# Two transfers issued by ACT, a norm by products with ones, and one wide rank-bias product per stage

## The chip, the core and the metric

The kernel runs on one core of a Trainium2 chip. The metric is the device time of one execution in microseconds. Each time comes from several executions of the compiled program; the median is given with the lowest and highest. One more execution runs under the profiler, and every row shown here comes from that one.

## The reference

The input x is 2 x 1024 x 256 in fp32, with one conditioning row of 256 values per batch entry. Two layers are added to it one after the other.

```python
# layer 0
c = (ada - mean(ada)) / sqrt(var(ada) + 1e-5) * ln_gamma + ln_beta      # 2 x 256
h = gelu(c @ W1 + bias1)                                               # exact gelu
a1, b1, a2, b2 = split(h @ W2 + bias2, 4)                              # each 2 x 256 x 8
mid = gelu(x @ base_down + (x @ a2) @ b2.T)
x = x + (x + mid @ base_up.T + (mid @ b1) @ a1.T)
# layer 1
gate_in = [mean over all rows, mean without middle third, mean without first third]
scores = softmax((gate_in @ gate_w + gate_b) * (1 + scale) + shift)    # scale, shift from silu(cond)
weights = top 2 of 4 experts, normalised; experts 1 and 2 skip a third of the rows each
x = x + sum over the chosen experts of weight * mask * (gelu(x @ ew1 + eb1) @ ew2 + eb2)
      + gelu(x @ sw1 + sb1) @ sw2 + sb2                                # shared expert, 256 -> 1024 -> 256
```

## The kernel before

The data lie transposed: channels on the 128 partitions, rows of x along the free axis, in four blocks of 512 rows (two per batch entry). The work has three phases.

**The start.** The low-rank parts of layer 0 are not applied to x. They are multiplied out and added to the base matrices, so that PE needs one "effective" matrix per batch entry and stage (stage 0 is down, stage 1 is up). For this, the small parameters `par` come first; the two conditioning rows are normed on DVE from a copy of them that stands on every partition (lines 420 to 437); the hidden product with W1 (line 734) is followed on ACT by a gelu; its result is spread into `h_diag` on DVE (line 443). Then the chunks of W2, 1 MB each, are multiplied with `h_diag`: `rank_side_a` takes two chunks and makes one factor, `rank_side_b` takes one chunk for each half of the other factor. Both start from a product with the bias rows (`rank_bias`, line 691), which opens the accumulation in PSUM. ACT copies the factors to SBUF (`rank_a`, `rank_b`), `fold` multiplies them, DVE adds the base matrix and splits the sum into a high and a low part (`effective`, lines 459 to 473). Each product of large tiles is made of three fp32r products of high and low parts (lines 680 to 682), which is where x_hi, x_lo, eff_hi and eff_lo come from: ACT rounds x to x_hi (line 328), DVE subtracts to get x_lo (line 477).

**Layer 0.** `mid_high` and `mid_low` make the products with x_hi and x_lo of a block, ACT applies the gelu, DVE splits the result, `mid_down` makes the second product. The rank products and folds of stage 1 stand between the products of stage 0 on PE's list.

**Layer 1.** Twelve visits (the shared expert on four blocks, then two chosen experts per batch entry on two blocks each) of four steps each. A step is twelve products up and twelve products down, of 512 columns. `result` adds each visit to x on DVE, in two pieces per tile, since the weight changes at a third of the rows. SP stores a tile when its last visit is done, and waits for all stores at the end.

**What sets the order.** Each engine has a hand-written list, and semaphores are the only link. `spin(n)` on PE issues n fp32 products of ones with ones into a bank that is read by nobody. An fp32 product stands in the trace as two matmuls. PSUM has eight banks: four in `up_ps`, four in `down_ps`; the two rank factors use `down_ps` banks 0 and 1, the folds banks 2 and 3. All loads are issued by SP, in the order of lines 232 to 261; ACT has only its table loads ahead of the norm's square root.

## Time and profile before

| what | us |
|---|---|
| timed runs: median (lowest to highest) | 317.04 (316.89 to 320.97), 3 runs |
| the profiled execution, its own time | 316.55 |
| its span in the profile | 314.8 |
| PE busy in the span | 309.4 (98%) |
| DVE, ACT busy in the span | 173.2, 112.5 |
| first matmul, first product of 512 columns, start of the last DVE step pair | 2.01, 21.27, 311.45 |
| DMA: moved, mean over the span | 24.46 MB, 78 GB/s |

The times of rows count from the start of the span, which is 1.75 us shorter than the execution's own time. PE is the engine with nearly no idle time; idle time of the others costs nothing unless PE waits for it. A matmul is pipelined, its end is modelled, and its row can reach into the next one: the start of the next row tells the pace better than the duration. The filler products of `spin` count as busy.

### The profile page before, as it was taken

How to read it: one execution, taken by the hardware profiler on the slowest of the kernel's cores; microseconds unless marked ns; L12 is line 12 of the kernel's file. 1: busy time of each engine (PE TensorE's matmuls, PEld its weight loads, DVE VectorE, ACT ScalarE, POOL GpSimd, SP SyncE). 2: the span in 40 equal slices, each digit the busy share in tenths (PEclk: the TensorE clock that was granted, in tenths of full speed). 3: DMA queues.
4: the chain of work that ended last, by engine and by line, in shares of the span. 5: the costliest groups of instructions: out<-in, count | busy, mean ns of one | idle time of the engine just before them, and what ended most of it. 6: DMA issues, size and time to landing. Idle time of an engine off the chain costs nothing.

```text
span 314.8 us, 3894 instructions
## 1 busy us (share of the span) xinstructions
PE 309.4 (98%) x1554; PEld 254.5 (81%) x1554; DVE 173.2 (55%) x268; ACT 112.5 (36%) x180; POOL 1.4 (0%) x22
## 2 busy tenths in 40 slices
PE   7999999999999999999999999999999999999995
PEld 6787878888888888888888888888888888888884
DVE  2067699968666626448253665355482544433442
ACT  4334687451334322353313433222533122221310
POOL 1000000000000000000000000000000000000000
PEclk9999999999999999999999999999999999999999
DMA  6999600003322400042200224010010000000101
GB/s 244 410 395 420 280 4 0 2 0 116 150 69 67 133 2 0 0 126 77 67 0 0 69 68 133 2 67 1 0 69 0 0 2 0 0 0 2 67 1 67
DMA packets 6370, 24.46 MB, mean 78 GB/s; under 512 B 712, under 2 KB 712, under 8 KB 5328
## 3 DMA queue, kind: packets, MB, share of 16 engines
q1 hardware_dynamic: 6352, 24.22, 21.1%
q8 instruction: 12, 0.20, 0.2%
q14 instruction: 6, 0.05, 0.0%
HBM read 22.12 MB, written 2.10 MB: 77 GB/s over the span
## 4 chain that ended last, share of the span: by engine, by line
PE 98%; POOL 0%; DVEq 0%; DVE 0%; issue 0%; POOLq 0%
PE down_ps L680 15%; PE down_ps L681 15%; PE down_ps L682 15%; PE up_ps L680 14%; PE up_ps L681 14%; PE up_ps L682 14%; PE up_ps L687 3%; PE down_ps L697 3%; PE up_ps L776 1%; PE up_ps L785 1%; PE down_ps L724 1%; PE up_ps L777 1%; PE down_ps L691 1%; PE up_ps L734 0%; PE up_ps L745 0%; DVEq L72 0%
## 5 line engine op out<-in xcount | busy, mean ns | idle before, releaser
L483 DVE CAST h_hi<-act_out 128x1024 fp32r<-128x1024 f32 x48 | 33.3, 694 | 111.7 <-ACT act_out L335 111.7
L335 ACT ACTIVATE act_out<-up_ps,bias_sel 128x512 f32<-128x512 f32 x64 | 44.1, 689 | 118.6 <-PE up_ps L682 118.6
L485 DVE TENSOR_TENSOR h_lo<-act_out,h_hi 128x1024 fp32r<-128x1024 f32 x48 | 58.8, 1226 | 1.6
L680 PE MATMUL up_ps<-x_hi,wa_lo 128*128 128x512 f32 x128 | 49.9, 390 | 0.0
L682 PE MATMUL up_ps<-x_lo,wa_hi 128*128 128x512 f32 x128 | 49.8, 389 | 0.0
L681 PE MATMUL up_ps<-x_hi,wa_hi 128*128 128x512 f32 x128 | 49.8, 389 | 0.0
L682 PE MATMUL down_ps<-h_lo,wa_hi 128*128 128x512 f32 x128 | 49.8, 389 | 0.0
L680 PE MATMUL down_ps<-h_hi,wa_lo 128*128 128x512 f32 x128 | 49.8, 389 | 0.0
L681 PE MATMUL down_ps<-h_hi,wa_hi 128*128 128x512 f32 x128 | 49.8, 389 | 0.0
L335 ACT ACTIVATE act_out<-up_ps,par 128x512 f32<-128x512 f32 x32 | 21.8, 688 | 46.2 <-PE up_ps L682 46.2
L680 PEld LDWEIGHTS up_ps<-x_hi,wa_lo 128*128 128x128 f32 x128 | 24.0, 188 | 5.0
L682 PEld LDWEIGHTS down_ps<-h_lo,wa_hi 128*128 128x128 f32 x128 | 24.0, 188 | 5.0
L682 PEld LDWEIGHTS up_ps<-x_lo,wa_hi 128*128 128x128 f32 x128 | 24.0, 188 | 5.0
L680 PEld LDWEIGHTS down_ps<-h_hi,wa_lo 128*128 128x128 f32 x128 | 24.0, 188 | 5.0
L681 PEld LDWEIGHTS down_ps<-h_hi,wa_hi 128*128 128x128 f32 x128 | 24.0, 188 | 4.9
L681 PEld LDWEIGHTS up_ps<-x_hi,wa_hi 128*128 128x128 f32 x128 | 24.0, 188 | 4.9
L680 PE MATMUL up_ps<-x_hi,wb_lo 128*128 128x512 f32 x64 | 24.9, 389 | 0.0
L681 PE MATMUL up_ps<-x_hi,wb_hi 128*128 128x512 f32 x64 | 24.9, 389 | 0.0
L682 PE MATMUL up_ps<-x_lo,wb_hi 128*128 128x512 f32 x64 | 24.9, 389 | 0.0
L680 PE MATMUL down_ps<-h_hi,wb_lo 128*128 128x512 f32 x64 | 24.9, 389 | 0.0
L681 PE MATMUL down_ps<-h_hi,wb_hi 128*128 128x512 f32 x64 | 24.9, 389 | 0.0
L682 PE MATMUL down_ps<-h_lo,wb_hi 128*128 128x512 f32 x64 | 24.9, 389 | 0.0
(126 smaller groups left out, 314.7 us busy)
## 6 DMA issues: line engine op xcount, KB each, us to landing
landing<-experts SPq DMA_DIRECT2D x20, 512.0 KB, 4.0
w<-w SPq DMA_DIRECT2D x8, 1024.0 KB, 15.2
x<-xT SPq DMA_DIRECT2D x4, 512.0 KB, 15.8
yT<-x SPq DMA_DIRECT2D x8, 256.0 KB, 2.0
par<-small SPq DMA_DIRECT2D x1, 313.0 KB, 2.8
w1s<-w SPq DMA_DIRECT2D x1, 256.0 KB, 3.3
base_w<-base SPq DMA_DIRECT2D x1, 256.0 KB, 8.5
w1s<-base SPq DMA_DIRECT2D x1, 256.0 KB, 21.7
```

Of the source, the lines that this page charges most:

```text
L335: a.activation(act_out[:, pair % 2, j, :], up_ps[:, 2 * (pair % 2) + j, :], func, **bias(j)).then_inc(s_gelu, 1)
L483: v.tensor_copy(hi, src).then_inc(s_hi, 1)
L485: v.tensor_tensor(lo, src, hi.bitcast(fp32), ALU.subtract).then_inc(s_split, 1)
L680: mm(dst, w_lo, v_hi, start=start, stop=False)
L681: mm(dst, w_hi, v_hi, start=False, stop=False)
L682: return mm(dst, w_hi, v_lo, start=False, stop=stop)
L687: mm(SPIN_PS, ones[:, :], ones[:, :], start=True, stop=True)
L691: mm((LRA_PS, LRB_PS)[side], auxs[:, 0:P], auxs[:, at:at + D], start=True, stop=True)
L697: return mm(dst[quad:quad + 32, :], h_diag[:, at:at + 32], rows_sb[:, part, :], start=False, stop=True, skip_group_check=True)
L724: last = mm(EFF_PS[b][:, at:at + P], lr_a[:, b, k * P:(k + 1) * P], lr_b[:, lh * P:(lh + 1) * P], start=True, stop=True)
L776: mm(dst, eff_lo[0][:, b, k, n], x_hi[:, blk, k, :], start=k == 0, stop=False)
L777: mm(dst, eff_hi[0][:, b, k, n], x_hi[:, blk, k, :], start=False, stop=False)
```

## The change

- The small parameters lose the copy of the conditioning rows on every partition (626 values per partition become 114). SP issues that load and then the first chunk of W2; the loads of W1 and of the bias rows are issued by ACT, ahead of its first table load.
- The norm: the mean comes from a PE product of ones with the conditioning columns, DVE subtracts it and squares, a second PE product with ones gives the sum of squares, and ACT takes the root straight from PSUM. The fillers ahead of the hidden product are 2, 1 and 4 instead of 10.
- The rank bias: one product of 512 columns per stage fills both factors of the stage, which now share a bank (bank 0 for stage 0, bank 1 for stage 1). Both stand behind the hidden product, so the two single bias products later on are gone. PE waits for ACT's copy of one factor before it writes the next into the same bank. Fillers behind the biases: 6 for 8, and 6 for 5 before side B.
- Stage 1 on PE: `mid_low(2)` ahead of side B's first half, `mid_high(3)` ahead of the fold. ACT: `rank_b(1, 0)` behind the gelu. DVE: `x_rest(3)` and `mid_split(2)` ahead of the first `effective` of stage 1.
- The end: `result` takes the later piece of a tile first, and the last tile is stored in two pieces, each as it is ready.

```diff
--- before.py
+++ after.py
...
 C_SBIAS = C_EBIAS + BIASES * E
-C_CROW = C_SBIAS + BIASES
-SMALLC = C_CROW + B * D
+SMALLC = C_SBIAS + BIASES
...
-        stats = sb("stats", [P, B, 6])
-        moments = sb("moments", [P, B, 2])
+        squares = sb("squares", [P, KT, B])
         rstd = sb("rstd", [P, B])
...
-        sb("pad", [P, 216])
+        sb("pad", [P, 232])
         x = sb("x", [P, BLOCKS, KT, N])
...
         down_ps = pb("down_ps", [P, 2 * KT, N])
+        MEAN_PS, VAR_PS = up_ps[:, 2, 0:B], up_ps[:, 2, B:2 * B]
         HC_PS = up_ps[:, 0, 0:KT * B]
         MOD_PS = up_ps[:, 1, 0:B * 2 * E]
-        LRA_PS, LRB_PS = down_ps[:, 0, 0:D], down_ps[:, 1, 0:D]
+        LRA_PS = [down_ps[:, stage, 0:D] for stage in range(2)]
+        LRB_PS = [down_ps[:, stage, D:2 * D] for stage in range(2)]
         EFF_PS = [down_ps[:, 2 + b, :] for b in range(B)]
...
         s_dve = sem("dve_step_done")
-        s_var = sem("variance_ready")
+        s_mean = sem("cond_mean_done")
+        s_square = sem("cond_squares_ready")
+        s_var = sem("cond_variance_done")
         s_std = sem("deviation_ready")
...
             sp.dma_start(par[:, :], small).then_inc(s_small, 16)
-            sp.dma_start(w1s[:, :, :], w1).then_inc(s_w1, 16)
-            sp.dma_start(auxs[:, :], aux).then_inc(s_aux, 16)
...
                     for k in range(KT):
-                        sp.wait_ge(s_evac, MID_TILES + n * KT + k + 1)
-                        sp.dma_start(out[:, blk, k, :], x[:, blk, k, :]).then_inc(s_out, 16)
-            sp.wait_ge(s_out, 16 * BLOCKS * KT)
+                        if n == len(VISITS) - 1 and k == KT - 1:
+                            for i, (_, lo, hi) in enumerate(reversed(PARTS[blk % HALVES])):
+                                sp.wait_ge(s_evac, MID_TILES + n * KT + KT + i)
+                                sp.dma_start(out[:, blk, k, lo:hi],
+                                             x[:, blk, k, lo:hi]).then_inc(s_out, 16)
+                        else:
+                            sp.wait_ge(s_evac, MID_TILES + n * KT + k + 1)
+                            sp.dma_start(out[:, blk, k, :], x[:, blk, k, :]).then_inc(s_out, 16)
+            sp.wait_ge(s_out, 16 * (BLOCKS * KT + 1))
...
             a = nc.scalar
+            act.dma_start(w1s[:, :, :], w1).then_inc(s_w1, 16)
+            act.dma_start(auxs[:, :], aux).then_inc(s_aux, 16)
             a.preload_act_table(ACT.Sqrt)
...
             act.wait_ge(s_var, 1)
-            a.activation(rstd[:, :], moments[:, :, 1], ACT.Sqrt, bias=eps[:, 0:1]).then_inc(s_std, 1)
+            a.activation(rstd[:, :], VAR_PS, ACT.Sqrt, bias=eps[:, 0:1],
+                         scale=1.0 / D).then_inc(s_std, 1)
             a.preload_act_table(ACT.Gelu)
...
                 for b in range(B):
-                    last = a.activation(lr_a[:, b, :], LRA_PS, ACT.Identity,
+                    last = a.activation(lr_a[:, b, :], LRA_PS[stage], ACT.Identity,
                                         scale=par[:, C_ROWS + b:C_ROWS + b + 1])
...
                 n = slice(lh * P, (lh + 1) * P)
-                a.activation(lr_b[:, n], LRB_PS[:, n], ACT.Identity).then_inc(s_lrb_sb, 1)
+                a.activation(lr_b[:, n], LRB_PS[stage][:, n], ACT.Identity).then_inc(s_lrb_sb, 1)
...
             rank_a(1)
-            rank_b(1, 0)
             x_half(3)
             gelu_pair(2, ACT.Gelu, no_bias)
+            rank_b(1, 0)
             rank_b(1, 1)
...
             dve.wait_ge(s_small, 16)
-            for b in range(B):
-                at = C_CROW + b * D
-                last = v.bn_stats(stats[:, b, :], par[:, at:at + D])
-            step(last)
-            for b in range(B):
-                last = v.bn_aggr(moments[:, b, :], stats[:, b, :])
-            last.then_inc(s_var, 1)
             cond = par[:, C_COND:C_COND + KT * B].rearrange("p (k b) -> p k b", k=KT)
-            dve.wait_ge(s_var, 1)
-            step(v.tensor_tensor(cnorm[:, :, :], cond, over_k(moments[:, :, 0]), ALU.subtract))
+            dve.wait_ge(s_mean, 1)
+            step(v.scalar_tensor_tensor(cnorm[:, :, :], over_k(MEAN_PS), -1.0 / D, cond, ALU.mult,
+                                        ALU.add))
+            v.tensor_tensor(squares[:, :, :], cnorm[:, :, :], cnorm[:, :, :],
+                            ALU.mult).then_inc(s_square, 1)
             step(v.tensor_tensor(cnorm[:, :, :], cnorm[:, :, :],
...
             mid_split(1)
+            x_rest(3, 0)
+            mid_split(2)
             effective(1, 0, 0)
-            x_rest(3, 0)
             effective(1, 0, 1)
-            mid_split(2)
             effective(1, 1, 0)
...
                         dve.wait_ge(s_dn, (n + 1) * PAIRS)
-                    for third, lo, hi in PARTS[h]:
+                    end = n == len(VISITS) - 1 and dt == KT - 1
+                    for third, lo, hi in reversed(PARTS[h]):
                         src = down_ps[:, (n % 2) * KT + dt, lo:hi]
...
                                 ALU.add)
-                    last.then_inc(s_evac, 1)
+                        if end:
+                            last.then_inc(s_evac, 1)
+                    if not end:
+                        last.then_inc(s_evac, 1)
...
-            def rank_bias(stage, side):
-                at = P + (2 * stage + side) * D
-                mm((LRA_PS, LRB_PS)[side], auxs[:, 0:P], auxs[:, at:at + D], start=True,
+            def rank_bias(stage):
+                at = P + 2 * stage * D
+                mm(down_ps[:, stage, :], auxs[:, 0:P], auxs[:, at:at + 2 * D], start=True,
                    stop=True)
...
                     for k in range(KT):
-                        last = rank_rows(LRA_PS, rows_sb, r, k, (r - 4 * c) * KT + k)
+                        last = rank_rows(LRA_PS[stage], rows_sb, r, k, (r - 4 * c) * KT + k)
                 if c == 1:
...
                 pe.wait_ge(s_w2[stage][2 + lh], 16)
+                pe.wait_ge(s_lra_sb, stage + 1)
+                if lh == 1:
+                    pe.wait_ge(s_lrb_sb, KT * stage + 1)
                 rows_sb = w2s[stage][:, 2 + lh, :].rearrange("p (g n) -> p g n", n=P)
...
                     for k in range(KT):
-                        last = rank_rows(LRB_PS[:, lh * P:(lh + 1) * P], rows_sb, r, k, r * KT + k)
+                        last = rank_rows(LRB_PS[stage][:, lh * P:(lh + 1) * P], rows_sb, r, k,
+                                         r * KT + k)
                 last.then_inc(s_lrb, 1)
...
             pe.wait_ge(s_const, 1)
-            spin(10)
+            spin(2)
+            pe.wait_ge(s_small, 16)
+            for k in range(KT):
+                at = C_COND + k * B
+                last = mm(MEAN_PS, ones[:, :], par[:, at:at + B], start=k == 0, stop=k == KT - 1)
+            last.then_inc(s_mean, 1)
+            spin(1)
+            pe.wait_ge(s_square, 1)
+            for k in range(KT):
+                last = mm(VAR_PS, ones[:, :], squares[:, k, :], start=k == 0, stop=k == KT - 1)
+            last.then_inc(s_var, 1)
+            spin(4)
             pe.wait_ge(s_w1, 16)
...
             pe.wait_ge(s_aux, 16)
-            rank_bias(0, 0)
-            rank_bias(0, 1)
-            spin(8)
+            rank_bias(0)
+            rank_bias(1)
+            spin(6)
             pe.wait_ge(s_diag, 1)
...
             rank_side_a(0, 1)
-            spin(5)
-            pe.wait_ge(s_lra_sb, 1)
-            rank_bias(1, 0)
+            spin(6)
             rank_side_b(0, 0)
...
             fold(0, 1, 1)
-            rank_bias(1, 1)
...
             rank_side_a(1, 1)
+            mid_low(2)
             rank_side_b(1, 0)
-            mid_low(2)
+            mid_high(3)
             pe.wait_ge(s_eff, B * KT)
...
             fold(1, 0, 1)
-            mid_high(3)
             rank_side_b(1, 1)
...
         everywhere(np.concatenate([a["L1_cond_gate_b"], a["L1_cond_time_b"]])), ebias,
-        vec(a["L1_cond_sb1"]), vec(a["L1_cond_sb2"]), everywhere(a["cond_1024"])], axis=1)
+        vec(a["L1_cond_sb1"]), vec(a["L1_cond_sb2"])], axis=1)
     w1 = rows(a["L0_cond_W1"]).reshape(P, KT, D)
...
```

Three places of the order, as the lists stand. The first is PE's list from the first filler to side A of stage 0; the names are those of the program (`up_ps` and `down_ps` are PSUM, `par` the small parameters, `w_0` the chunks of stage 0). Before:

```order
L687 MATMUL up_ps<-ones 128x128 [waits constants_set]
L687 MATMUL up_ps<-ones 128x128 x9
L734 MATMUL up_ps<-cnorm,w1s 128x2 [waits cond_normed,w1_loaded]
L734 MATMUL up_ps<-cnorm,w1s 128x2 x3
L691 MATMUL down_ps<-auxs 128x256 [waits rank_bias_loaded]
L691 MATMUL down_ps<-auxs 128x256
L687 MATMUL up_ps<-ones 128x128 x8
L697 MATMUL down_ps<-w_0,h_diag 32x256 [waits w2_00_loaded,diag_ready]
L697 MATMUL down_ps<-w_0,h_diag 32x256 x7
```

With the change:

```order
L696 MATMUL up_ps<-ones 128x128 [waits constants_set]
L696 MATMUL up_ps<-ones 128x128
L746 MATMUL up_ps<-par,ones 128x2 [waits small_loaded]
L746 MATMUL up_ps<-par,ones 128x2
L696 MATMUL up_ps<-ones 128x128
L751 MATMUL up_ps<-squares,ones 128x2 [waits cond_squares_ready]
L751 MATMUL up_ps<-squares,ones 128x2
L696 MATMUL up_ps<-ones 128x128 x4
L758 MATMUL up_ps<-cnorm,w1s 128x2 [waits cond_normed,w1_loaded]
L758 MATMUL up_ps<-cnorm,w1s 128x2 x3
L700 MATMUL down_ps<-auxs 128x512 [waits rank_bias_loaded]
L700 MATMUL down_ps<-auxs 128x512
```

Two products with ones now stand between the fillers, each with a wait of its own, and the bias products have twice the columns.

The second is PE's list in stage 1, from side A's second chunk to the first product behind the fold (`x_lo` rows are `mid_low(2)`, `x_hi` rows the start of `mid_high(3)`). Before:

```order
L697 MATMUL down_ps<-w_1,h_diag 32x256 [waits w2_11_loaded]
L697 MATMUL down_ps<-w_1,h_diag 32x256 x7
L697 MATMUL down_ps<-w_1,h_diag 32x128 [waits w2_12_loaded]
L697 MATMUL down_ps<-w_1,h_diag 32x128 x15
L785 MATMUL up_ps<-x_lo,eff_hi 128x512 [waits x_lo_ready]
L785 MATMUL up_ps<-x_lo,eff_hi 128x512 x3
L724 MATMUL down_ps<-lr_b,lr_a 128x128 [waits rank_b_copied,rank_a_copied,effective_ready]
L724 MATMUL down_ps<-lr_b,lr_a 128x128
L724 MATMUL down_ps<-lr_b,lr_a 128x128 [waits rank_b_copied,rank_a_copied]
L724 MATMUL down_ps<-lr_b,lr_a 128x128
L776 MATMUL up_ps<-x_hi,eff_lo 128x512 [waits gelu_done,effective_ready,x_hi_ready]
```

With the change:

```order
L706 MATMUL down_ps<-w_1,h_diag 32x256 [waits w2_11_loaded]
L706 MATMUL down_ps<-w_1,h_diag 32x256 x7
L806 MATMUL up_ps<-x_lo,eff_hi 128x512 [waits x_lo_ready]
L806 MATMUL up_ps<-x_lo,eff_hi 128x512 x3
L706 MATMUL down_ps<-w_1,h_diag 32x128 [waits rank_a_copied,w2_12_loaded]
L706 MATMUL down_ps<-w_1,h_diag 32x128 x15
L797 MATMUL up_ps<-x_hi,eff_lo 128x512 [waits gelu_done,effective_ready,x_hi_ready]
```

Side B's first half now waits for ACT's copy of side A (`rank_a_copied`), and `mid_low(2)` stands between the two; the fold has moved behind `mid_high(3)`.

The third is the head of SP's list, the issue of loads (`w_0` again the chunks). Before:

```order
L232 DMA par<-small 128x626
L233 DMA w1s<-w 128x512
L234 DMA auxs<-aux 8x1152
L237 DMA w_0<-w 128x2048 x2
L243 DMA base_w<-base 128x512
```

With the change:

```order
L234 DMA par<-small 128x114
L237 DMA w_0<-w 128x2048 x2
L243 DMA base_w<-base 128x512
L237 DMA w_0<-w 128x2048 x2
L240 DMA x<-xT 128x1024 x2
```

The loads of `w1s` and `auxs` have left SP's list; they are the first two rows of ACT's.

## Rows read from the trace of the kernel before

**Rows 1.** the page, part 1: busy us, share of the span, instructions

```profile
PE 309.4 (98%) x1554; PEld 254.5 (81%) x1554; DVE 173.2 (55%) x268; ACT 112.5 (36%) x180; POOL 1.4 (0%) x22
```

**Rows 2.** timeline of PE: start us, us, engine line op out<-in, count

```profile
2.01 4.03 PE L687 MATMUL up_ps<-ones 128*128 128x128 f32 x20 [2.01 <-POOL idx_down L293]
5.87 0.98 PE L734 MATMUL up_ps<-cnorm,w1s 128*128 128x2 f32 x8
6.78 1.12 PE L691 MATMUL down_ps<-auxs 8*128 8x256 f32 x4
7.84 2.05 PE L687 MATMUL up_ps<-ones 128*128 128x128 f32 x16
9.82 1.09 PE L697 MATMUL down_ps<-w,h_diag 128*32 128x256 f32 x16
10.84 0.62 PE L745 MATMUL up_ps<-mod_prod,ones 128*128 128x16 f32 x4
...
18.01 1.12 PE L697 MATMUL down_ps<-w,h_diag 128*32 128x128 f32 x32
...
20.64 0.69 PE L691 MATMUL down_ps<-auxs 8*128 8x256 f32 x2
21.27 0.50 PE L776 MATMUL up_ps<-x_hi,eff_lo 128*128 128x512 f32 x1
...
22.30 0.39 PE L776 MATMUL up_ps<-x_hi,eff_lo 128*128 128x512 f32 x1
...
23.21 1.07 PE L785 MATMUL up_ps<-x_lo,eff_hi 128*128 128x512 f32 x4
```

**Rows 3.** line L687 from 2 to 5.1 and 5.5 to 5.9: ns min/median/max

```profile
L687 PE MATMUL up_ps<-ones x14: 421/421/582, 2.0 to 4.9; 128*128 128x128 f32 x14
...
L687 PE MATMUL up_ps<-ones x5: 275/275/275, 5.3 to 5.8; 128*128 128x128 f32 x5
```

**Rows 4.** timelines of DVE and, last row, of ACT up to 6 us

```profile
3.58 0.75 DVE L423 BATCH_NORM_STATS2 stats<-par 128x6 f32<-128x256 f32 x2 [3.58 <-DMA par<-small]
...
5.32 0.16 DVE L435 TENSOR_TENSOR cnorm<-cnorm,rinv 128x4 f32<-128x4 f32 x1
5.52 0.16 DVE L436 TENSOR_TENSOR cnorm<-cnorm,par 128x4 f32<-128x4 f32 x1
...
4.72 0.30 ACT L302 ACTIVATE rstd<-moments,eps 128x2 f32<-128x2 f32 x1 [2.70 <-DVE moments L426]
```

**Rows 5.** timeline of SP, which issues the loads

```profile
0.74 0.39 SPq L232 DMA_DIRECT2D par<-small  x1
...
2.08 0.82 SPq L237 DMA_DIRECT2D w<-w  x2
...
4.04 1.14 SPq L237 DMA_DIRECT2D w<-w  x1
```

**Rows 6.** DMA issues, line by line: KB each, us to landing; last, from 4 to 5

```profile
par<-small SPq DMA_DIRECT2D x1, 313.0 KB, 2.8
...
w<-w SPq DMA_DIRECT2D x1, 1024.0 KB, 13.9
```

**Rows 7.** stretches: us, busy us of each engine, PEclk, DMA share, GB/s

```profile
3.60:4.50 0.90, 0.90 (x6) 0.90 (x5) 0.86 (x4) 0.00 (x0) 0.00 (x0) 1.00 0.52 151
...
6.00:18.00 12.00, 12.00 (x129) 9.48 (x127) 0.99 (x5) 4.62 (x9) 0.00 (x0) 1.00 1.00 389
```

**Rows 8.** timeline of DVE where the first layer starts

```profile
21.56 2.35 DVE L477 TENSOR_TENSOR x_lo<-x,x_hi 128x1024 fp32r<-128x1024 f32 x2
```

**Rows 9.** timeline of ACT in stage 1; waits from 38 to 42 us

```profile
31.27 0.84 ACT L317 ACTIVATE lr_a<-down_ps,par 128x256 f32<-128x256 f32 x2 [3.59 <-PE down_ps L697]
...
PEld down_ps L680 <- DVE eff_lo L471: 0.3, 1, 0.3
```

**Rows 10.** timeline of DVE at the end; stores, us to landing

```profile
311.45 0.87 DVE L640 SCALAR_TENSOR_TENSOR x<-down_ps,third_w,x 128x170 f32<-128x170 f32 x2 [0.48 <-PE down_ps L682]
...
yT<-x SPq DMA_DIRECT2D x8, 256.0 KB, 2.0
```

## The prediction

> **What bounds the kernel now.** I read the page's busy shares first: PE is busy 309.4 us, 98% of the span [rows 1]. So only the ends can give anything: the span begins with 2.01 us before PE's first matmul and closes with what follows its last one. Between them the timeline of PE shows no gap, but "busy" here is partly filler: the rows of L687 are products of ones with ones whose result nobody reads, 20 passes from 2.01 and 16 more from 7.84 [rows 2]. (One fp32 matmul is two rows in the trace; I call each a pass.) The real work of the first layer starts at 21.27, with the first product of 512 columns [rows 2]. From there PE works through a fixed list, so every microsecond by which 21.27 moves, moves the end.
>
> What sets 21.27? I followed three chains. First PE's own list: each piece starts where the one before it ends, 5.87, 6.78, 7.84, 9.82 and so on, and no other engine ended an idle time there; the filler counts are constants, so a shorter list starts the layer sooner only if the inputs are there. Second the norm of the conditioning rows: DVE waits for the small parameters until 3.58, and its last step starts at 5.52 and takes 0.16, so the rows are normed at 5.68 and the product L734 starts at 5.87 [rows 2, 4]. PE reaches that place at about the same time, since ten filler products need 2.01 to about 5.8. Third the loads: the last chunk of stage 0, issued at 4.04, lands 13.9 us later, 17.9 [rows 5, 6], and PE takes it up at 18.01 [rows 2]. The DMA engines are full from 6 to 18 (share 1.00, 389 GB/s) and half idle from 3.6 to 4.5 (0.52, 151 GB/s) [rows 7]. All three chains thus arrive nearly together, and the change must move all three.
>
> The clock has to be read from durations. A filler pass takes 421 ns up to about 5.1 and 275 ns after 5.5 [rows 3]: PE starts at the lower of its two levels (1.2 GHz) and is at 2.4 GHz before 5.5, after passes without a break since 2.01, though the granted clock from 3.6 to 4.5 says 1.00 [rows 7].
>
> **Loads.** The parameter block shrinks from 626 to 114 values per partition (the diff), 313 KB to 58 KB, so 255 KB leave the stream: 0.6 us at 389 to 420 GB/s. The first chunk is issued at 2.08 now, three issues behind the start at 0.74; with w1 and aux issued by ACT two of these slots of 0.45 fall away, 0.9 us [rows 5]. The last chunk then lands 0.6 to 0.9 earlier, about 17.1. ACT's two issues cost it some 0.8 us ahead of a table load of 1.28 us that nobody needs before 5; if that cover were gone ACT would be late by just those 0.8. The block itself landed 2.8 us after its issue, at 3.56 [rows 6]. A store of 256 KB at the end needs 2.0 [rows 10], so a 58 KB load lands between 2.5 (a bit under the store) and 3.5 (no gain). I take 2.9, since the first packets share the engines with w1, which is issued at the same time.
>
> **Norm.** From the landing to L734 is 2.3 us today. The new path has two trips through PE. No row shows a four-pass product at the low clock; the one at the high clock (L745) takes 0.62 [rows 2], twice that is 1.24. I take 1.15 for the mean product, all at the low clock, and 1.0 for the second, which runs into the raise. Then: wait 0.05; mean 1.15; two dependent DVE steps of 0.2 plus 0.04, 0.42 (steps follow each other by 0.20, 5.32 and 5.52) [rows 4]; variance 1.0; ACT's root 0.30 [rows 4] with 0.15 of signalling; three DVE steps 0.56; signal and weight load 0.15. Sum 3.8. From 2.9 that gives 6.7 for L734 instead of 5.87: **+0.85**. The bounds are 2.5+3.2 = 5.7 (-0.15, both products at 0.62) and 3.5+4.1 = 7.6 (+1.7). Two BN statistics steps leave DVE, which pays for none of it on the path. Four fewer filler products stand in front (ten to 2+1+4 = 7), and they are no longer what PE waits behind.
>
> **Behind the norm, on PE's list.** Bias products: the two narrow ones take 6.78 to 7.84, 1.06; a single one 20.64 to 21.27, 0.63, and there are two such [rows 2]. A further pair of passes is so 0.43, 0.22 per pass of 256 columns. Two products twice as wide have four passes, each 0.22 longer: +0.88. The two single ones disappear: -1.26. Filler: eight products are 1.98 (7.84 to 9.82), so two fewer are -0.50, and one more at the later place is +0.25. Sum **-0.63**.
>
> **What is late next.** With the last bias gone, L776 follows the fold directly. The second tile, at 22.30 today [rows 2], would come at 21.67; it needs the eff tile that DVE has ended when it begins the x_lo pair at 21.56 [rows 8], so nothing is lost. L785 wants x_lo of the first block at 22.6 instead of 23.21 [rows 2]; DVE starts the pair at 21.56 and half of 2.35 is over at 22.75. That is a new wait of 0.15 to 0.25: **+0.2**. Relative to the chunk, PE wants it at 18.01+0.85, and it is there at 17.1: no load is waited for.
>
> **Stage 1.** The same products in another order. ACT's copy of side A starts at 31.27 and takes 0.84, to 32.1 [rows 9]; side B now needs it, as both sides lie in one bank, and the four passes of mid_low stand between as cover (1.1 us). x_hi of block 3 moves ahead of nothing it needs: after 32.1 it takes 1.05, and mid_high(3) comes at about 33.2. If this cover is short, 0.1 or 0.2 is lost. Gained is the 0.3 us for which PE waits for eff_lo behind the last fold, since two eff tiles are made later but both still before their use [rows 9]: I put **-0.1** for the whole stage, bounds -0.3 and +0.4.
>
> **Tail.** The last two DVE steps take 0.87 from 311.45, the store's landing 2.0 after an issue [rows 10]. The wide part first (two thirds of the columns) lets its store start some 0.3 earlier, and the last store has a third of the bytes. Its issue stays where it was. A full store moves its bytes in about 0.65 us, a third of that is 0.2: **-0.25**, bounds -0.45 and +0.1 (rows of 680 bytes move slower than I think, or queue behind the first store). The new step order in all other results costs nothing, as PE waits for none of them (98%).
>
> **The sum.** +0.85 -0.63 +0.2 -0.1 -0.25 = +0.1. The profiled execution took 316.55; its sum is 316.65. The median of the timed runs is 317.04, 0.5 above the profiled one, and one of the three lies at 320.97. Between 316.65 and 317.15 I put the forecast at **316.9 us, no change**; 2% is 6.3 us, about what a measurement of this kernel can tell from no change.
>
> **A rule weighed: the clock.** Rows first: seven fillers with two waits between them replace ten without a break, and the raise at about 5.2 came out of unbroken passes [rows 3]. The Trainium skill (TensorE: Matmul & The Clock Gate, Part 1: The HAM clock gate) says that the array stays at the half rate until it has been busy for some time, and that the number of slow matmuls at the start differs between runs of one kernel. By it the raise may come late, which is rival C. A shift of the raise in either direction could also come by chance.
>
> **A rule weighed: the second issuer.** The Trainium skill (DMA: Bandwidth & Descriptors, Issuing engines are not separate DMA queues) says that transfers started by several engines run on the same 16 DMA engines and interleave, so that only the issuing time is saved. This trace agrees as far as it goes (issues 0.45 apart, engines full from 6 us on), and it speaks against the early landing: rival B.
>
> **Rivals.**
> - **A, the inputs lead.** The block lands at 2.5, and a four-pass product with two columns costs little more than at the high clock. L734 then starts between 5.7 and 6.2, the wait for x_lo stays at 0.2, and the sum is -0.4 to -0.9 against the forecast: 316.0 to 316.5, most likely 316.2, at the extreme 315.5. For it: the 0.52 share of the DMA engines from 3.6 to 4.5 shows room. Against: slow passes of the fillers, 421 ns.
> - **B, the change does not speed up the block.** It interleaves with w1 and lands at 3.4 to 3.5. L734 starts at about 7.3, +0.6: 317.5. For it: the 2.8 us from issue to landing hold only 0.7 us of bytes. Against: nothing else was in the way of the block before, either.
> - **C, slower: the clock rises late.** PE pauses behind two fillers, and again behind each of the two small products. If the clock rises only after L734 has begun, four fillers take 1.7 instead of 0.9 (a slow pass every 0.22, 14 from 2.0 to 4.9 [rows 3]) (+0.4 on the path) and L734's eight passes 2.1 instead of 1.05: +1.5, 318.4. If it also takes in the wide biases (+1.8) and the six fillers (+1.3), 321.5. The point from which it decides is 6.7, the start of L734. For it: the raise came only after passes without a break since 2.01. Against: the pauses are a few tenths each.
>
> **Chances.** Forecast within 316.5 to 317.3: 0.36. A 0.27, B 0.17, C 0.15, anything else (a lost cover in stage 1, a bank conflict) 0.05. The range 315.6 to 318.5 takes in A, B, the forecast and the cheaper half of C. Faster by over 2% would need 6.3 us out of a start and tail that hold 25: 0.01. Slower by over 2% needs C in full and more: 0.02. Same: 0.97.
>
> **What would show it.** In the profile after: DVE's first step starts at about 4.1 (it waits for PE, not for the load); L758, the new line of the hidden product, starts at 6.7; the filler passes change from 421 to 275 ns before that; the wide biases take about 1.9; the first L797 at about 21.5 and the last of DVE's steps to the end 0.25 shorter than today. I am wrong in mechanism if L758 starts before 5.9 (A) or the passes at 7 us still take 421 ns (C), and if a load ends any wait of PE behind 5 us, the third chain was misread.

## The result: slower by 1.9%, above the forecast's range

The changed kernel took 325.06 us as the median of four runs (323.89 to 326.07); the kernel before, timed beside it, 319.0 (316.89 to 320.97). The ratio is 1.0188, 95% interval 1.0119 to 1.0257. The forecast was 316.9, with a range that ended at 318.5. The whole interval lies above 1, so it is slower; it also holds 1.02, so whether the loss is more or less than 2% these four runs don't settle.

The 79 runs of the kernel before that stand beside the experiments below fall into three groups, 48 at 316.5 to 317.7, 9 at 318.1 to 318.9 and 22 at 320.7 to 321.1, and the trace that I predicted from is one of the first group. The share of the upper group is not steady: 13 of 30, 2 of 13, 1 of 19 and 6 of 17 runs in the four measurements. Two of the four runs beside the changed kernel are of the upper group, so the 1.9% is against a mixture; against the first group it is about 2.5%. Traces shown further down tie the upper group to a late rise of TensorE's clock, and the middle one to an early rise with a fall behind it (mean granted clock 0.993 to 0.995).

The profiled execution of the changed kernel took 326.04, its span is 324.3 (9.5 longer than 314.8). The page, first PE's busy time, then the granted clock in 40 slices, then the queue on which ACT issues and the landing of w1 behind its issue:
```profile
span 324.3 us, 3889 instructions
PE 317.8 (98%) x1550; PEld 258.7 (80%) x1550; DVE 172.4 (53%) x265; ACT 112.3 (35%) x180; POOL 1.4 (0%) x22
...
PEclk9999999999999999999999999999999999999999
...
w1s<-w ACTq DMA_DIRECT2D x1, 256.0 KB, 3.6
```
Against [rows 1] PE has four passes fewer and is busy 8.4 us longer; it is idle 1.1 us longer. Most of the loss is not waiting: its products take longer. The timeline of PE (start us, us, what, count of passes, idle time before) says where, against [rows 2]:
```profile
2.01 1.22 PE L696 MATMUL up_ps<-ones 128*128 128x128 f32 x4 [2.01 <-POOL idx_down L299]
4.08 1.01 PE L746 MATMUL up_ps<-par,ones 128*128 128x2 f32 x4 [0.85 <-DMA par<-small]
4.95 0.78 PE L696 MATMUL up_ps<-ones 128*128 128x128 f32 x2
5.62 1.01 PE L751 MATMUL up_ps<-squares,ones 128*128 128x2 f32 x4
6.50 2.05 PE L696 MATMUL up_ps<-ones 128*128 128x128 f32 x8
8.34 1.71 PE L758 MATMUL up_ps<-cnorm,w1s 128*128 128x2 f32 x8
9.98 3.77 PE L700 MATMUL down_ps<-auxs 8*128 8x512 f32 x4
13.68 2.93 PE L696 MATMUL up_ps<-ones 128*128 128x128 f32 x12
16.54 1.96 PE L706 MATMUL down_ps<-w,h_diag 128*32 128x256 f32 x16
18.43 1.04 PE L769 MATMUL up_ps<-mod_prod,ones 128*128 128x16 f32 x4
19.30 2.05 PE L696 MATMUL up_ps<-ones 128*128 128x128 f32 x8
21.29 1.90 PE L706 MATMUL down_ps<-w,h_diag 128*32 128x256 f32 x16
23.11 1.60 PE L696 MATMUL up_ps<-ones 128*128 128x128 f32 x12
...
29.80 0.50 PE L797 MATMUL up_ps<-x_hi,eff_lo 128*128 128x512 f32 x1
```
L758, the old L734, starts at 8.34 instead of 5.87, +2.47. The first product of 512 columns starts at 29.80 instead of 21.27, +8.53: nine tenths of all that was lost lie ahead of it. The same work takes twice as long in one stretch and not in the other: 12 filler passes took 2.86 from 13.68 on, and 1.54 from 23.11 on. The view of the filler's line (min/median/max ns and the first and last start), from 5 to 22 and from 23.2 to 24.8:
```profile
L696 PE MATMUL up_ps<-ones x30: 421/421/581, 4.9 to 20.9; 128*128 128x128 f32 x30
```
```profile
L696 PE MATMUL up_ps<-ones x12: 275/275/377, 23.1 to 24.4; 128*128 128x128 f32 x12
```
421 ns is the pace before the clock went up in [rows 3], 275 the pace after it. TensorE was at the lower of its two levels (1.2 GHz) up to about 23 us, not up to 5.2. The row PEclk above hides it: it reads 9 from the first slice on, as the granted clock reads 1.00 ahead of the first rise in every trace of this case. The pace of a pass is the only witness there.

### The profile page after: what moved, and what is told of

Same layout as the page of the kernel before. It is cut to its first block, busy times and chain, and to the rows that moved or that the text cites. A ratio compares the mean times of both kernels' runs of the same rounds, so it can differ in the third digit from the quotient of the medians.

```text
span 324.3 us, 3889 instructions
## 1 busy us (share of the span) xinstructions
PE 317.8 (98%) x1550; PEld 258.7 (80%) x1550; DVE 172.4 (53%) x265; ACT 112.3 (35%) x180; POOL 1.4 (0%) x22
## 4 chain that ended last, share of the span: by engine, by line
PE 98%; DMA 1%; DVE 0%; DVEq 0%; issue 0%
PE down_ps L691 15%; PE down_ps L690 15%; PE down_ps L689 15%; PE up_ps L691 13%; PE up_ps L690 13%; PE up_ps L689 13%; PE down_ps L706 3%; PE up_ps L696 3%; PE up_ps L797 1%; PE up_ps L806 1%; PE down_ps L737 1%; PE up_ps L798 1%; PE down_ps L700 1%; DMA par<-small 1%; PE up_ps L758 0%; PE up_ps L746 0%
```

## The experiments

Theories. **P**, the pause: two fillers and then a wait for the parameter block break the stretch of passes out of which the clock rises. **W**, weak work: products of two columns, and bias products that use 8 rows of the array, stand where full-sized fillers stood, and PE may be without a gap and the clock still stays down or falls. **W2** is its second half alone, the 8 rows. **L**, the loads: the block lands late, as two engines issue at once. **O**, the order of stage 1 and the tail. Each edit is against the changed kernel (labels a_) or against the one before (b_, c_). All ratios are to the kernel before, timed beside the run; they are not quotients of the medians, which jump between the groups. The time of a rise or fall is from one trace per kernel; for the other runs it is inferred from their times and mean clocks.

**Ten fillers ahead of the first small product.** L696's two go back to ten:
```diff
             pe.wait_ge(s_const, 1)
-            spin(2)
+            spin(10)
             pe.wait_ge(s_small, 16)
```


> The changed kernel with ten fillers instead of two ahead of its wait for the small parameters; nothing else differs. In the changed kernel's trace the fillers came every 213 ns until about 22.6 us, in the kernel before only until 5.2. Theory P (pause: PE's wait from 2.9 to 4.1 us, behind two fillers, keeps the clock low for the next 18 us): the clock rises at about 5.2 again, L758 starts near 8.7 (5.8 + 0.6 + 0.4 + 0.6 + 0.45 + 0.6 + 0.15), the first product of 512 columns near 23.5, and the time is 318.5 to 320 although eight fillers were added. Rival W (light work: products of two columns and the wide bias products of 8 rows hold the clock down wherever they stand): the rise at 5.2 does not come or does not last, the first product of 512 columns is at 31 or later, and the time is 325 to 328.


Measured: 323.58 (321.16 to 328.15 in 10 runs), ratio of the seven lowest 1.0112 [1.0055, 1.0168], between the two forecasts. In its trace the clock goes up at 4.9, as the kernel before does, and the first 512-column product starts at 24.77, 5.0 earlier than in the changed kernel. So the head of the list matters. But the clock fell again at 11.7, in the fillers behind the wide biases, and the mean clock of seven other runs, 0.977 to 0.995, has such a fall too. One piece of fillers can bring the early rise back; it does not keep the clock up. Waits are not wholly absent here: PE is idle for 0.21 us at 6.75 and 0.17 at 8.53.

**The pause alone**, put into the kernel before:
```diff
-            spin(10)
+            spin(2)
+            pe.wait_ge(s_small, 16)
+            spin(8)
```


> The kernel before with its ten fillers cut in two and eight: PE waits for the small parameters (landed at 3.56) between them; the products are the same. P: the clock rises late, as in the changed kernel, L776 starts some 5 to 9 us later than 21.27 and the time is 322 to 326. W: the pause of 0.7 us costs at most 0.5, the clock rises by about 6 us and the time is 317 to 318.


Measured: 320.19 (317.98 to 322.51), ratio 1.0034 [0.9975, 1.0092]: five runs at 318.0 to 318.6 and five at 321.75 to 322.5. The trace, one of the lower five, has the rise at 7.3 and L736 (the old L734) at 7.40. Here the first 512-column product starts at 22.77, 1.5 us later than before: 0.65 is the wait, the rest slow passes up to 7.3. If the five upper runs are those with a late rise, that is 5 of 10, against 13 of 30 of the kernel before beside them. So these runs don't show that a pause makes the late rise commoner, nor rule out a small share.

**Narrow bias products again**, in the changed kernel: four of 256 columns, fillers as before, and the second stage's pair stands behind side A again instead of in front of it (not shown in the cut below). The second product of a pair now opens in the bank that holds the first, and the output is not the reference's; the run is for its time alone.
```diff
             def rank_bias(stage):
...
+                for side in range(2):
+                    at = P + (2 * stage + side) * D
+                    mm(down_ps[:, stage, side * D:(side + 1) * D], auxs[:, 0:P],
+                       auxs[:, at:at + D], start=True, stop=True)
...
```


> The changed kernel with four bias products of 256 columns instead of two of 512, two of them where the kernel before has its third, and 8 and 5 fillers there as in the kernel before; the shared banks and the norm stay. P: the clock still rises at 20 us or later, time 323.5 to 326. W, if the wide products are the light work that counts: the rise comes before 12 us and the time falls to 318 to 320.


Measured: 323.24 (322.33 to 323.59, 9 runs), ratio 1.0100 [1.0057, 1.0144]; first 512-column product at 27.33, clock up at 17.1. The wide biases at the low clock are worth about 2 of the 8.5 us, but without them the clock still comes up late. Neither forecast held: the rise is earlier than P said (20 or later) and later than W said (before 12).

**The norm alone**, in the kernel before: smaller block, the two products with ones, fillers 2, 1 and 4; loads, biases, order and tail stay as they were.
```diff
-            spin(10)
+            spin(2)
+            pe.wait_ge(s_small, 16)
...
+                last = mm(MEAN_PS, ones[:, :], par[:, at:at + B], start=k == 0, stop=k == KT - 1)
+            last.then_inc(s_mean, 1)
+            spin(1)
...
+                last = mm(VAR_PS, ones[:, :], squares[:, k, :], start=k == 0, stop=k == KT - 1)
+            last.then_inc(s_var, 1)
+            spin(4)
```


> The kernel before with only the norm changed: small parameters of 58 KB, mean and variance by products with ones, fillers 2, 1 and 4 ahead of L734's counterpart; all loads from SP in the old order. P: the small parameters land sooner than 3.56, about 3.0, since w1 comes behind them in the same queue, the pause is 0.3 us or less, and the clock rises in between: time 317 to 323, depending on whether it still rises late. W: it rises late also here (the two-column products are light) and the time is 322 to 326. If ACT's issue of w1 is what delayed the small parameters to 4.03, this run shows them at 3.2 or earlier.


Measured: 321.78 (320.86 to 322.28), ratio 1.0076 [1.0034, 1.0119], and all ten runs of it lie in that range. The timeline of PE:
```profile
2.00 1.22 PE L685 MATMUL up_ps<-ones 128*128 128x128 f32 x4 [2.00 <-POOL idx_down L294]
3.02 0.85 PE L731 MATMUL up_ps<-par,ones 128*128 128x2 f32 x4
3.73 0.78 PE L685 MATMUL up_ps<-ones 128*128 128x128 f32 x2
4.41 1.01 PE L736 MATMUL up_ps<-squares,ones 128*128 128x2 f32 x4
5.28 2.05 PE L685 MATMUL up_ps<-ones 128*128 128x128 f32 x8
7.13 1.71 PE L743 MATMUL up_ps<-cnorm,w1s 128*128 128x2 f32 x8
8.76 2.07 PE L689 MATMUL down_ps<-auxs 8*128 8x256 f32 x4
10.76 3.78 PE L685 MATMUL up_ps<-ones 128*128 128x128 f32 x16
14.47 1.56 PE L695 MATMUL down_ps<-w,h_diag 128*32 128x256 f32 x16
15.96 0.62 PE L754 MATMUL up_ps<-mod_prod,ones 128*128 128x16 f32 x4
```
No row has an idle time behind 2.00: PE is never without work, and every row up to 14.47 has the slow durations. The clock goes up at 15.5, behind 16 filler passes in one piece. This run decides against P as the whole cause: without any pause the rise is late, by the trace, and by the times in all ten runs, where the kernel before had 13 of 30 beside it. The norm's list alone does it. Two things differ in that list, products of 2 columns between the fillers and a first piece of 4 filler passes instead of 20; no run parts them, so W is supported here and not shown.

**w1 and aux issued by SP again**, right behind the block, the rest of the change kept:
```diff
             sp.dma_start(par[:, :], small).then_inc(s_small, 16)
+            sp.dma_start(w1s[:, :, :], w1).then_inc(s_w1, 16)
+            sp.dma_start(auxs[:, :], aux).then_inc(s_aux, 16)
...
             a = nc.scalar
-            act.dma_start(w1s[:, :, :], w1).then_inc(s_w1, 16)
-            act.dma_start(auxs[:, :], aux).then_inc(s_aux, 16)
```


> The changed kernel with w1 and the bias rows issued by SP again, behind the small parameters and ahead of the chunks; all else as changed. Theory Q (the load of w1 from ACT's queue shares the DMA engines with the small one and delays it): the small parameters land at 2.6 instead of 4.0, the hidden product starts at 7.1 instead of 8.3, the chunks land 2.5 us later (last of stage 0 at 17.6); the time is 322 to 323.5, 1.5 to 3 less than the changed kernel's 325, since the clock also rises earlier. Rival (the small rows of 456 bytes are slow by themselves): it lands at 3.6 or later also here and the time stays at 324 to 326.


Measured: 322.75 (322.37 to 322.87, 4 runs), ratio 1.0143 [1.0074, 1.0212], 2.3 below the changed kernel. The first 512-column product starts at 26.45, as in the run of the norm alone (26.39), and the rise is at 17.2. The landing of the block behind its issue, in this run and then in the changed kernel:
```profile
DMA to landing us min/median/max: 2.0/2.0/2.0
```
```profile
  PEld up_ps L746: 1.1, 1
...
DMA to landing us min/median/max: 3.3/3.3/3.3
```
With one engine issuing, a 58 KB block lands 2.0 us later (1.8 in the run of the norm alone). With ACT issuing w1 at the same time it takes 3.3, and PE waits 0.8 us for it, as the timeline above showed at 4.08; in the four other variants of the changed kernel it takes 3.0 to 3.1. The first chunk is issued 0.9 us earlier there as well (1.19 instead of 2.08), and the run does not part its share from that of w1. The rise came earlier too, 17.2 instead of 23.0, as it did with narrow biases and the wait kept (17.1): each removal alone moved the rise by about 6 us, by one trace each.

**w1 and aux from ACT, in the kernel before**, behind the table load in ACT's list; the trace has the issue of w1 at 0.77 all the same, beside the table load:
```diff
-            sp.dma_start(w1s[:, :, :], w1).then_inc(s_w1, 16)
-            sp.dma_start(auxs[:, :], aux).then_inc(s_aux, 16)
...
             a.preload_act_table(ACT.Sqrt)
+            act.dma_start(w1s[:, :, :], w1).then_inc(s_w1, 16)
+            act.dma_start(auxs[:, :], aux).then_inc(s_aux, 16)
```


> The kernel before with w1 and the bias rows issued by ACT behind its first table load (at 2.0 us); PE's list is untouched. Theory L (loads are not what sets the first product of 512 columns, PE's list is): the last chunk of stage 0 lands at 15 to 16 instead of 17.9, and the first product of 512 columns stays within 0.2 of 21.27 where the clock rises at 5.2; time 316.5 to 318.5 by the clock's moment, as the kernel before. Rival (the chunk at 17.9 holds PE): the product comes 0.3 or more earlier.


Measured: 319.43 (317.77 to 321.39, 10 runs), ratio 1.0058 [1.0016, 1.0100]. Here it is the 313 KB block that shares the engines: it lands 3.6 behind its issue instead of 2.8 [rows 6] (up to 3.1 in other traces with w1 from SP), the rows are normed later, and PE idles:
```profile
2.01 3.90 PE L687 MATMUL up_ps<-ones 128*128 128x128 f32 x20 [2.01 <-POOL idx_down L291]
6.64 1.02 PE L734 MATMUL up_ps<-cnorm,w1s 128*128 128x2 f32 x8 [0.73 <-DVE cnorm L436]
7.59 1.33 PE L691 MATMUL down_ps<-auxs 8*128 8x256 f32 x4
8.85 3.44 PE L687 MATMUL up_ps<-ones 128*128 128x128 f32 x16
```
The last chunk of stage 0 landed at 15.3 instead of 17.9, and nothing became earlier for it. So what the second issuer saves goes to loads that nobody waits for, while the one load that the start waits for pays. The clock, too: it went up at 5.0, fell at 8.4, came back at 11.8.

**Order of stage 1 and tail alone**, in the kernel before; the start is untouched.
```diff
-            rank_side_b(1, 0)
             mid_low(2)
+            rank_side_b(1, 0)
+            mid_high(3)
...
-                    for third, lo, hi in PARTS[h]:
+                    for third, lo, hi in reversed(PARTS[h]):
```


> The kernel before with two parts of the change that lie apart from each other: the order of stage 1 on PE, ACT and DVE (without the shared banks) and the end (later piece first, last tile stored in two pieces). By my sum the stretch from the first product of 512 columns to mid_down is 17.4 or 0.1 shorter, and the stretch from the start of the last matmul to the end of the span 3.5 instead of 3.75. By the changed kernel's trace, where they were 18.4 and 3.9: if the order itself costs, 17.8 or more; if the removed bias product and the waits behind it did that, 17.4; the tail 3.9 in any case.


Measured, one run: 321.46. It caught the late rise in a start list that is word for word that of the kernel before. The filler's line from 2 to 14.5, and the timeline of PE:
```profile
L697 PE MATMUL up_ps<-ones x36: 421/421/581, 2.0 to 13.4; 128*128 128x128 f32 x36
```
```profile
2.00 4.63 PE L697 MATMUL up_ps<-ones 128*128 128x128 f32 x20 [2.00 <-POOL idx_down L299]
6.43 1.71 PE L744 MATMUL up_ps<-cnorm,w1s 128*128 128x2 f32 x8
8.06 2.07 PE L701 MATMUL down_ps<-auxs 8*128 8x256 f32 x4
```
So twenty filler passes in one piece, with no product of 2 columns among them, do not make the early rise certain either. The first 512-column product starts at 25.76, 4.5 behind [rows 2], and 4.5 more than the 316.55 of the trace before is 321.05: the group of the kernel before at 320.7 to 321.1 is most likely this, the same list, and the rise at about 14.9 instead of 5.2. From there to the first product of the second half (mid_down) it takes 17.83, against 17.43 before: the order of stage 1 costs 0.40 where I had put -0.1. From the start of the last product to the end of the span it takes 3.94, against 3.75: the tail costs 0.2 where I had put -0.25.

**More fillers in the changed kernel**, so that PE has no pause and reaches the biases with the clock up: 10, 4 and 9 instead of 2, 1 and 4.
```diff
-            spin(2)
+            spin(10)
...
-            spin(1)
+            spin(4)
...
-            spin(4)
+            spin(9)
```


> The changed kernel with fillers 10, 4 and 9 instead of 2, 1 and 4, so that PE has no wait ahead of L758; the wide bias products stay. With ten fillers alone the clock rose at 4.9 us, fell at 11.7 and rose again at 15.2. Theory N (the norm's waits and two-column products make PE too idle in the eyes of the clock gate, the wide bias products do not): the clock rises near 5 and stays up, the first product of 512 columns comes at about 23.5 and the time is 319 to 320.5 in nearly all runs, though there are 11 more fillers than in the run with ten. Rival W2 (the wide bias products of 8 rows pull the clock down): it falls again behind them, at 11 to 14 us, and the time is 322 to 325.


**The same with biases on 128 rows**: the wide products of `auxs` (8 rows) become products of ones with ones (128 rows) of the same 512 columns; the bias is left out.
```diff
-                at = P + 2 * stage * D
-                mm(down_ps[:, stage, :], auxs[:, 0:P], auxs[:, at:at + 2 * D], start=True,
-                   stop=True)
+                mm(down_ps[:, stage, :], ones[:, :],
+                   ones[:, :].unsqueeze(1).to_broadcast([P, 4, P]), start=True, stop=True)
```


> The changed kernel with fillers 10, 4 and 9, as in the run in which the clock rose at 6.5, fell at 13.3 and rose again at 16.7, and now with the two wide bias products made of ones on all 128 rows instead of 8 rows of bias (the same columns and duration; the bias is left out of the rank factors, so the output is not the reference's). Theory W2 (products of 8 rows do not count as work for the clock gate): the clock stays up once it has risen, and the time falls by 1.5 to 2, to 320.5 to 321. Rival H (the eight two-column products of the hidden layer do it): it falls again at 11 to 14 us and the time stays at 322.4 to 323.2.


Measured: 322.67 (322.41 to 323.19, 4 runs), ratio 1.0146 [1.0077, 1.0216], for the first; 321.21 (320.8 to 321.49, 4 runs), ratio 1.0122 [1.0097, 1.0146], for the second. A view of stretches (from:to, busy us and count of PE, then of its weight loads, DVE, ACT, POOL, then the granted clock, the DMA share, GB/s), of 8 rows first, where the biases run from 11.15 to 13.06:
```profile
6.60:13.20 6.60, 6.60 (x48) 5.34 (x47) 1.09 (x7) 3.45 (x6) 0.00 (x0) 1.00 1.02 427
13.40:16.60 3.20, 3.20 (x24) 2.56 (x26) 0.02 (x1) 1.09 (x1) 0.00 (x0) 0.50 0.96 335
16.80:20.00 3.20, 3.20 (x39) 2.14 (x31) 0.34 (x2) 0.08 (x1) 0.00 (x0) 1.00 1.02 421
```
And of 128 rows, the biases from 11.85 to 13.65:
```profile
8.20:13.40 5.20, 5.20 (x39) 4.48 (x39) 0.69 (x4) 2.90 (x5) 0.00 (x0) 1.00 1.02 427
13.60:16.60 3.00, 3.00 (x34) 2.29 (x32) 0.19 (x1) 1.63 (x3) 0.00 (x0) 1.00 0.97 374
```
PE is busy all through in both, and the columns are the same. With 8 rows the clock fell behind the biases, and the mean clock of all four runs (0.993 to 0.995) has such a fall in it; with 128 rows the trace has none ahead of PE's last product, and the mean clock is 0.998 to 1.000 in all four. This supports W2, on four runs each, but the rows are not all that differs: the values are ones instead of bias rows, the two were measured on different chips, and the trace of 128 rows has the rise at 8.1 instead of 6.5, so that its biases come 3.7 and not 4.6 us behind the rise. Nor do 8 rows always bring a fall: the narrow biases of the kernel before had none, by the mean clock (0.998 to 1.000), in the 48 runs of its first group.

**Three repairs of the kernel before.** If the rise depends on fillers in one piece, start them earlier. The ones are set by POOL's first instruction with a semaphore of their own, so PE starts at 0.99 instead of 2.01; 13 fillers, then 3 ahead of the biases and 5 behind them instead of 8 behind.
```diff
+            nc.gpsimd.memset(ones[:, :], 1.0).then_inc(s_ones, 1)
...
-            pe.wait_ge(s_const, 1)
-            spin(10)
+            pe.wait_ge(s_ones, 1)
+            spin(13)
```


> The kernel before, with ones set first by POOL under a semaphore of its own, so that the fillers begin at about 1.0 instead of 2.0 us, 13 instead of 10 of them, and three of the eight fillers behind the biases moved ahead of them. The kernel before shows three groups of times, 316.8 to 317.6, 318.2 to 318.7 and 320.7 to 321.1; in one profile the clock rose at 5.2 and stayed, in a kernel with the same list up to there it rose at 14.9. Theory G (the groups are the moments at which the clock rises or falls, and an earlier, longer run of fillers makes the early rise certain): 316.8 to 318.4 in all runs, median 317. Rival (the moment is chance whatever PE does): again a third or more of the runs at 320.7 or above.


Measured: 317.02 (316.8 to 318.99), ratio 0.9999 [0.9967, 1.0032]; seven runs at 316.8 to 317.55, three at about 318.97, none at 321. No run shows the late rise, but the kernel before had it in only 1 of 19 runs beside these, so ten runs don't show that it is gone. A fall behind the biases is still there: the trace, of a run at 318.98, has one at 10.1.

Then with w1 and aux from ACT behind the table load as well, and the later fillers cut (16 early, then 2, 2, 2 and 3), as the chunks come earlier (the loads move as in the run above):
```diff
+            spin(16)
...
-            spin(8)
+            spin(2)
...
-            spin(4)
+            spin(2)
...
-            spin(5)
+            spin(3)
```


> As the run with the early fillers, with w1 and the bias rows issued by ACT behind its table load (which brought the last chunk of stage 0 to 15.3 us and the small parameters to 4.4), 16 early fillers, and 9 of 17 fillers between the hidden product and side B instead of the 17 of the kernel before. Theory L (PE's list sets the start of layer 0 and the loads now leave room): the first product of 512 columns at about 19.8 instead of 21.3, time 315.3 to 316, the best of all. Rival (the clock falls when fillers are taken out): it falls or rises late, 318 to 320.


Measured: 316.13 (315.84 to 319.64), ratio 1.0011 [0.9973, 1.0049]: six runs at 315.8 to 316.2, the lowest of the case, and four at 319.5 to 319.6 with a mean clock of 0.989. Here the last chunk of stage 0 landed at 16.7 and allowed a shorter list (first 512-column product at 20.56 against 21.27), but in four runs of ten the clock takes the gain back.

Last a mixture: early ones, w1 back on SP, only aux from ACT, and 4 fillers between L735 and the biases.
```diff
+            spin(14)
...
+            spin(4)
             pe.wait_ge(s_aux, 16)
...
-            spin(8)
+            spin(2)
...
-            spin(4)
+            spin(3)
...
-            spin(5)
+            spin(3)
```


> A version meant to be better than both: the kernel before with early fillers (14), four fillers ahead of the bias products and two behind, 3 and 3 instead of 4 and 5 at the later places, and only the small load of the bias rows moved to ACT, behind its table load. Theory: the small parameters land at 3.6 (no second queue in their way), L734 starts at 6.0 to 6.6, and the first product of 512 columns at 20.3 to 20.6; with more work for PE between the hidden product and side A than in the run with both loads on ACT (which had 4 of 10 runs at 319.5) the clock falls less often: median 316.0 to 316.5, no run above 319. Rival (trimming fillers is what makes it fall, wherever they stand): a third of the runs at 319 or above again.


Measured: 316.52 (316.0 to 319.91, 12 runs, 11 of them at 316.0 to 316.75) against 317.47 for the kernel before (17 runs): ratio 0.9951 [0.9909, 0.9993], faster than the kernel before by about half a per cent, with an interval that ends just under 1. PE's timeline:
```profile
0.99 5.67 PE L688 MATMUL up_ps<-ones 128*128 128x128 f32 x28 [0.99 <-POOL ones L281]
6.50 0.95 PE L735 MATMUL up_ps<-cnorm,w1s 128*128 128x2 f32 x8
7.32 1.14 PE L688 MATMUL up_ps<-ones 128*128 128x128 f32 x8
8.38 1.13 PE L692 MATMUL down_ps<-auxs 8*128 8x256 f32 x4
```
The 28 passes in one piece span the rise at 5.8, and the 8 passes ahead of the biases take 1.06, at the pace of 2.4 GHz. Its lowest run is 0.5 under the lowest of the kernel before beside it, and its common group is about 0.6 lower (316.5 against 317.1). The rest of the gain is that no run lies at 321, against 6 of 17; one run of twelve, at 319.91 with a mean clock of 0.989, still has a fall.

## Why the prediction was wrong, term by term

The step that failed is one assumption under all prices: that TensorE's clock is up from about 5 us on, so that every row behind the norm keeps the duration that it had in the trace before. The clock came up at 23.0, and the rows up to there cost 7.2 us more. The sign that the prediction named for this, passes at 7 us that still take 421 ns, is in the rows.

**Norm: +0.85 forecast, +2.47 measured.** The chain itself was right: from the landing to normed rows took 3.8 us, as I had summed (landing 4.03, DVE's last step ends at 7.66, signal and weight load behind it). Two other things failed. I took 2.9 for the landing, between bounds of 2.5 and 3.5; it was 4.03, outside the bounds. The upper one rested on "no gain" against a block of 313 KB that had the engines to itself, but w1 from ACT now ran beside it. Rival B had the mechanism and a price of its own, 3.5 at most. It costs 1.1. The 3.3 us are the longest of five traces with two issuers, but the shortest (3.0, a landing at 3.7) is outside the bounds as well; with SP alone it landed at 2.6 and 2.7, near the lower bound. The Trainium skill (DMA: Bandwidth & Descriptors, Issuing engines are not separate DMA queues) says that such transfers interleave on the same engines. These traces agree: 3.0 to 3.3 us with two issuers against 1.8 and 2.0 with one for the small block, 3.6 against 2.8 to 3.1 for the large one. And the four fillers behind the second product, eight passes at 421 ns, held L758 from 6.50 to 8.34, 0.5 beyond the normed rows. I had written that the fillers "are no longer what PE waits behind".

**Behind the norm: -0.63 forecast, +6.06 measured.** From L758 to the first 512-column product it took 21.46 instead of 15.40. Row by row, by the starts in the timeline: L758's product 1.64 for 0.91, the wide biases 3.70 for 1.06, 12 filler passes 2.86 for 16 in 1.98, side A 1.89 for 1.02, and so on to 23.11, together +7.2, and then -1.2: the two removed biases (1.25) less one more filler (0.22), and 0.16 between the last fold and the first 512-column product. All of the +7.2 but 0.1 is the clock: in the run with biases on 128 rows, where it was up, the same stretch takes 14.30 (11.04 to 25.34), -1.10 against before. My arithmetic of columns was somewhat too careful (-0.63), but right in sign. What failed is the assumption under it.

**Rival C** was the one that happened, with B beside it. I gave it 0.15 and a largest price of 321.5. Two steps failed. I wrote against it that "the pauses are a few tenths each", as if only a pause could hold the clock down; the run of the norm alone has no pause, a rise at 15.5 and ten of ten times in that range. And I let the low clock end behind the six fillers. It lasted to 23.0, over side A, the modulation product, the next fillers and side A's second chunk as well (+3.0). The rule that I weighed, of the Trainium skill (TensorE: Matmul & The Clock Gate, Part 1: The HAM clock gate), says also that the slow start differs between runs of the same kernel. The two traces with one start list (5.2 and 14.9) agree. One of the three runs shown before the prediction, at 320.97, lies in the upper group. The prediction named it and gave it no weight; it was most likely a sample of the late rise.

**Late next: +0.2 forecast, and stage 1: -0.1; +0.97 measured for both** (29.80 to 48.20 against 21.27 to 38.70). The waits that end PE's idle time from 29 to 42 (us in total, times, longest):
```profile
PEld up_ps L797 <- DVE eff_lo L476: 0.5, 1, 0.5
...
PEld up_ps L806 <- DVE x_lo L482: 0.4, 1, 0.4
```
The wait for x_lo was foreseen, half as long. The one for eff_lo was not: I had DVE's second tile done when the x_lo pair begins and thought "nothing is lost". Up to the first x_lo product it is +0.41 in all. The rest, +0.56, lies behind it. Of it the order of stage 1 explains 0.40, by one trace of its own; 0.16 stays unexplained. Later, from 48.20 to the last product, the kernel gains 0.17 against before.

**Tail: -0.25 forecast, +0.16 measured.** DVE's last pair and SP's issues:
```profile
320.77 0.88 DVE L646 SCALAR_TENSOR_TENSOR x<-down_ps,third_w,x 128x342 f32<-128x342 f32 x2 [0.48 <-PE down_ps L691]
```
```profile
320.32 0.33 SPq L282 DMA_DIRECT2D yT<-x  x1
321.37 0.81 SPq L278 DMA_DIRECT2D yT<-x  x2
```
```profile
yT<-x SPq DMA_DIRECT2D x1, 85.0 KB, 2.1
```
The last store, a third of the bytes, lands 2.1 us after its issue; the whole one took 2.0 [rows 10]. I had taken the gain from the bytes and the head start of the wide part, and wrote that "its issue stays where it was"; it now stands behind another issue of 0.4 and starts 0.1 behind DVE's end (321.75 and 321.65). From the pair's start to the end is 3.49 instead of 3.32.

**Loads: right that PE waits for none, wrong in size.** The last chunk landed at 15.0, 2.9 earlier, not 0.6 to 0.9, but PE arrived later by more than that, so it was worth nothing. Part of the 2.9 is the trace I compared with: four traces with the old list of loads have it between 16.8 and 17.9. Nor is the issuing engine all of it: with the small block and w1 from SP it landed at 17.5 in the run of the norm alone and at 15.3 in the other. Why these two differ was not found.

The sum: 8.53 ahead of the 512-column products, 0.97 in stage 1, -0.17 behind it, 0.16 at the end, 9.49, the difference of the spans. Beside the group of the kernel before that also rises late (about 321.0) the changed kernel is 3 to 5 us longer, beside the common group 7 to 9.

What stays open: why two of the changed kernel's runs took 324.0 and two 326.05 (only one of the latter has a trace); what in the norm's list delays the first rise, the products of two columns or the short first piece of fillers; why the rise is at 23.0 in the changed kernel and at 17.1 or 17.2 without the wide biases or without the wait; and why one unchanged list rises at 5.2 in one run and at 14.9 in another. The fall behind the biases is tied to their rows by four runs against four, with the limits told above.

## What to carry to other kernels

Work that stands in for fillers at a kernel's start is judged by what it does to TensorE's clock, before its columns are counted: read the pace of like passes (here 421 or 275 ns), cost every row behind at both levels, and take a single slow run among the first ones as the other level's sample. Put the load that the start waits for alone on the engines, and let no other engine issue a large load beside it. Before a small gain of a repair is believed, count the groups of the kernel beside it: the share of late rises in an unchanged kernel went from 1 of 19 to 13 of 30. A shorter last store is worth nothing as long as issue and landing, not bytes, fill its 2 us.

## What the runs showed of the hardware

- With one unchanged start list the clock rose at 5.2 in one trace and at 14.9 in another, which is worth 4.5 us ahead of the first 512-column product (21.27 and 25.76) and fits the groups of run times at about 317 and 321.
- PE without a gap is not enough: such lists rose at 14.9, 15.5 and 17.2, the last two with two-column products between the fillers. Behind products of 8 rows an already high clock fell in four of four runs (one by its trace, three by their mean clock), behind ones of the same columns on 128 rows in none of four.
- The granted clock reads 1.00 ahead of the first rise although passes take 421 ns there. A fall behind a rise it does show (0.50), and the run's mean clock with it (0.993 to 0.995).
- A 58 KB load lands 1.8 to 2.0 us after its issue when w1 follows it on the same issuing engine and 3.0 to 3.3 when ACT issues w1 at the same time (and the first chunk follows 0.9 us earlier).
- An 85 KB store landed 2.1 us after its issue, the whole tile of 256 KB 2.0.
